# Four conditioned transformer layers on one core: wide layers with the next input transposed inside the output projection and scores on four array positions

## The diff under test

In the wide layers:

- The scores are issued in another order and with other destinations. The even head pair j of two writes as before, the odd one writes its two heads to the swapped halves of the partitions, so that four successive products lie on four array positions (row half, column half). Even pairs fill the first PSUM bank of psS and odd pairs the second, and both banks are announced at the end of the scores. The probability-value product reads the transposed probabilities in that new order.
- The two transposes of an input move from the head of the step (for tile t + 1) to the middle of the output projection (for tile t + 2). In layer 2 the projection is split in its two output chunks for that.
- VectorE modulates tile t + 2 and normalises tile t + 3 behind the q and k work of tile t + 1 and ahead of the addition (or gating) of the output of tile t, and no longer ahead of the softmax.
- ScalarE takes the first q chunk of tile t + 1 between the two exponentials of tile t (in layer 1 with its square), and the other chunks behind the second.

```diff
--- before.py
+++ after.py
@@ -350,15 +350,20 @@
             ready = {0: ("mask",), 1: ("e3",), 2: ("e2", "e3"), 3: ("mask",)}[L.li]
             after_all(pe, su["table"], [(L.s[r], t + 1) for r in ready] + [(L.s["sub1"], t)])
             if L.wide:
-                for j in range(HJ):
+
+
+                for i in range(HJ // 2):
                     for b in range(2):
-                        for hp in range(2):
-                            rows = slice(64 * hp, 64 * hp + 64)
-                            ins = nc.tensor.matmul(psS[rows, (2 * j + b) * N:(2 * j + b + 1) * N],
-                                                   L.qk[rows, j, b * N:(b + 1) * N],
-                                                   L.qk[rows, HJ + j, b * N:(b + 1) * N], start=True, stop=True)
-                    if j % 4 == 3:
-                        ins.then_inc(L.s[f"s{j // 4}"].sem, 1)
+                        for odd in range(2):
+                            at = wide_block(2 * i + odd, b) * N
+                            for hp in range(2):
+                                j = 2 * i + odd
+                                rows, half = slice(64 * hp, 64 * hp + 64), 64 * (hp ^ odd)
+                                ins = nc.tensor.matmul(psS[half:half + 64, at:at + N],
+                                                       L.qk[rows, j, b * N:(b + 1) * N],
+                                                       L.qk[rows, HJ + j, b * N:(b + 1) * N], start=True, stop=True)
+                            if i == HJ // 2 - 1 and b == 1:
+                                ins.then_inc(L.s[f"s{odd}"].sem, 1)
                 return
 
             for r in range(4):
@@ -373,6 +378,10 @@
                                                    L.qk[rows, KC + ch, b * N:(b + 1) * N], start=True, stop=True)
                 ins.then_inc(L.s[f"hr{r}" if r < 2 else f"s{r - 2}"].sem, 1)
 
+        def wide_block(j, b):
+
+            return (j % 2) * 8 + (j // 2) * 2 + b
+
         def narrow_block(r, ch, b):
 
 
@@ -413,15 +422,16 @@
 
 
             after_all(pe, su["table"], [(L.s["v"], t + 1), (L.s["pta"], t + 1)])
-            for j in range(HJ):
-                if j == 4:
+            for c in range(HJ):
+                odd, j = c // 4, 2 * (c % 4) + c // 4
+                if c == 4:
                     after_all(pe, su["table"], [(L.s["ptb"], t + 1)])
                 for b in range(2):
                     rows = slice(64 * b, 64 * b + 64)
                     for hp in range(2):
-                        h = 2 * j + hp
+                        h, half = 2 * j + hp, 64 * (hp ^ odd)
                         ins = nc.tensor.matmul(psO[64 * hp:64 * hp + 64, b * 512 + j * N:b * 512 + (j + 1) * N],
-                                               L.v[rows, h * 64:(h + 1) * 64], L.PT[rows, j, 64 * hp:64 * hp + 64],
+                                               L.v[rows, h * 64:(h + 1) * 64], L.PT[rows, c, half:half + 64],
                                                start=True, stop=True)
             ins.then_inc(L.s["pv"].sem, 1)
 
@@ -456,13 +466,13 @@
             if half == 1:
                 ins.then_inc(L.s["y"].sem, 1)
 
-        def pe_l2_y(pe, L, t):
+        def pe_l2_y(pe, L, t, q):
             after(pe, L.s["ote"], t + 1)
-            for q in range(KC):
-                for j in range(FJ):
-                    ins = nc.tensor.matmul(psP[:, q * P:(q + 1) * P], l2_wout[:, j, q * P:(q + 1) * P], L.oT[:, j, :],
-                                           start=(j == 0), stop=(j == FJ - 1))
-            ins.then_inc(L.s["y"].sem, 1)
+            for j in range(FJ):
+                ins = nc.tensor.matmul(psP[:, q * P:(q + 1) * P], l2_wout[:, j, q * P:(q + 1) * P], L.oT[:, j, :],
+                                       start=(j == 0), stop=(j == FJ - 1))
+            if q == KC - 1:
+                ins.then_inc(L.s["y"].sem, 1)
 
         def pe_l1_logits(pe, L, t):
             after(pe, L.s["x1e"], t + 1)
@@ -485,6 +495,7 @@
                     wide_qk(pe, L, 0, lambda: None)
                     pe_wide_v(pe, L, 0, 0)
                     pe_wide_v(pe, L, 0, 1)
+                    pe_transpose_x(pe, L, 1)
                     if L.li == 1:
                         pe_l1_turn(pe, L, 0)
                 else:
@@ -499,7 +510,7 @@
                     if L.li == 2 and behind:
                         pe_turn_out(pe, L, t - 1)
 
-                if ahead:
+                if ahead and not L.wide:
                     pe_transpose_x(pe, L, t + 1)
                 pe_scores(pe, L, t)
                 if behind and L.li != 2:
@@ -515,11 +526,14 @@
                     pe_wide_pv(pe, L, t)
                     if ahead:
                         pe_wide_v(pe, L, t + 1, 1)
+                    pe_wide_y = pe_l1_y if L.li == 1 else pe_l2_y
+                    pe_wide_y(pe, L, t, 0)
+                    if ahead >= 2:
+                        pe_transpose_x(pe, L, t + 2)
                     if L.li == 2:
-                        pe_l2_y(pe, L, t)
+                        pe_wide_y(pe, L, t, 1)
                         return
 
-                    pe_l1_y(pe, L, t, 0)
                     if ahead:
                         pe_l1_turn(pe, L, t + 1)
                     pe_l1_y(pe, L, t, 1)
@@ -790,6 +804,9 @@
                     dve_l1_qk(v, ch, L, 0, True)
                 else:
                     qk(v, ch, L, 0)
+                if L.wide:
+                    dve_modulate(v, ch, L, 1)
+                    dve_norm(v, ch, L, 2)
 
             def step(t, ahead, behind):
                 def gates_before():
@@ -800,10 +817,17 @@
                     if behind:
                         dve_l2_x(v, ch, L, t - 1)
 
+                def next_input():
+
+                    if ahead >= 2:
+                        dve_modulate(v, ch, L, t + 2)
+                    if ahead == 3:
+                        dve_norm(v, ch, L, t + 3)
+
                 ch.reset()
-                if ahead:
+                if ahead and not L.wide:
                     dve_modulate(v, ch, L, t + 1)
-                if ahead >= 2:
+                if ahead >= 2 and not L.wide:
                     dve_norm(v, ch, L, t + 2)
                 dve_softmax(v, ch, L, t)
                 if L.wide:
@@ -813,12 +837,14 @@
                         dve_l1_qk(v, ch, L, t + 1, ahead == 3, gates_before)
                     else:
                         gates_before()
+                    next_input()
                     dve_l1_x1(v, ch, L, t)
                 elif L.li == 2:
                     if ahead:
                         dve_l2_qk(v, ch, L, t + 1, x_before)
                     else:
                         x_before()
+                    next_input()
                     dve_l2_y(v, ch, L, t)
                 else:
                     if ahead:
@@ -850,22 +876,23 @@
             after(a, L.s[f"r{(i + 2) % 4}"], n if i < 2 else n + 1)
             nc.scalar.activation(L.sq[i % 2], L.qn[i], ACT.Square).then_inc(L.s[f"sq{i}"].sem, 1)
 
-        def act_qk(a, L, n):
-            if L.li == 1:
-                for i in range(4):
-                    after(a, L.s[f"i{i}"], n + 1)
+        def act_qk(a, L, n, chunks):
+
+            for i in chunks:
+                after(a, L.s[f"i{i}"], n + 1)
+                if L.li == 1:
                     after(a, L.s[f"t{i}"], n)
                     ps = (psW0 if i % 2 else psW1)[:, :].rearrange("p (a b) -> p a b", b=64)
                     nc.scalar.activation(L.qn[i], ps, ACT.Copy).then_inc(L.s[f"cp{i}"].sem, 1)
                     if i < 3:
                         act_l1_square(a, L, n, i)
-            if L.li == 2:
-                for i in (0, 2):
-                    after(a, L.s[f"i{i}"], n + 1)
+                else:
                     if i == 0:
                         after(a, L.s["s1"], n)
                     nc.scalar.activation(L.qk[:, 4 * i:4 * i + 4, :], psW1[:, :].rearrange("p (a b) -> p a b", b=P),
                                          ACT.Copy).then_inc(L.s[f"e{i}"].sem, 1)
+
+        ACT_QK = {0: (), 1: (0, 1, 2, 3), 2: (0, 2), 3: ()}
 
         def act_l1_turned(a, L, n, i):
 
@@ -918,7 +945,7 @@
                     narrow_o(t)
 
             def first():
-                act_qk(a, L, 0)
+                act_qk(a, L, 0, ACT_QK[L.li])
                 if L.li == 1:
                     act_l1_square(a, L, 0, 3)
                 act_v(a, L, 0)
@@ -931,8 +958,8 @@
                     nc.scalar.activation(E, E, ACT.Exp, scale=scale).then_inc(L.s[f"exp{i}"].sem, 1)
                     if i == 0 and behind:
                         finish(t - 1)
-                if ahead:
-                    act_qk(a, L, t + 1)
+                    if ahead:
+                        act_qk(a, L, t + 1, ACT_QK[L.li][1:] if i else ACT_QK[L.li][:1])
                 after(a, L.s["ta"], t + 1)
                 after(a, L.s["pv"], t)
                 psp = psP[:, :].rearrange("p (a b) -> p a b", b=P)
```

## The program it belongs to

```python
# layer 1
shift = silu(t) @ W_ada.T + b_ada
h = ln(x, ln1_g, ln1_b) + shift
qkv = (h @ Wqkv.T).reshape(b, n, 3, H, HD)            # H = 16, HD = 64
q = ln(qkv[:, :, 0].transpose(0, 2, 1, 3), qn_g, qn_b)
k = ln(qkv[:, :, 1].transpose(0, 2, 1, 3), kn_g, kn_b)
v = qkv[:, :, 2].transpose(0, 2, 1, 3)
attn = softmax(einsum('bhnd,bhmd->bhnm', q, k) / sqrt(HD))
x = x + einsum('bhnm,bhmd->bhnd', attn, v).transpose(0, 2, 1, 3).reshape(b, n, H * HD) @ Wout.T
# layer 2
x = x + g_msa * attention(modulate(layernorm(x), sh_msa, sc_msa), W_qkv, W_out, b_out)   # HEADS = 16, DH = 64
```

## Baseline

| | us |
|---|---|
| time, median of 3 runs | 3143.8 (3141.02 to 3148.51) |
| the profiled execution's own time | 3146.93 |
| its span in the trace | 3145.1 |
| TensorE matmul busy | 2813.3 (89%) |
| VectorE busy | 1723.7 (55%) |
| ScalarE busy | 916.6 (29%) |
| GpSimd busy | 332.6 (11%) |

### Profiler output for the unedited kernel

One profiled execution on the slowest core, in us unless ns is written; L12 is line 12 of the kernel. 1 busy time (PEld: TensorE's weight loads), 2 busy tenths in 40 slices (PEclk: granted clock), 3 DMA queues, 4 the chain that ended last, 5 costly groups with the idle time before them and its releaser, 6 DMA issues.

```text
span 3145.1 us, 68238 instructions
## 1 busy us (share of the span) xinstructions
PE 2813.3 (89%) x27492; PEld 2032.2 (65%) x27492; DVE 1723.7 (55%) x4229; ACT 916.6 (29%) x1647; POOL 332.6 (11%) x390
## 2 busy tenths in 40 slices
PE   7999699999999933998699999998997989979999
PEld 6788556666666631665588888885443877755555
DVE  5666677777777676231444444443333888842221
ACT  2333255555555500221122222222211233311110
POOL 1111001010010101232011111110000111100000
PEclk9999799999999955999799999998998899989999
DMA  5000000000000031342300000000000000000000
GB/s 184 0 0 0 8 17 27 24 23 27 20 27 20 18 114 50 85 126 47 109 0 0 0 0 0 0 0 1 0 0 0 1 0 0 0 1 14 14 14 14
DMA packets 62313, 77.40 MB, mean 25 GB/s; under 512 B 12640, under 2 KB 52064, under 8 KB 61728
## 3 DMA queue, kind: packets, MB, share of 16 engines
q1 hardware_dynamic: 56096, 67.88, 6.5%
q0 software_dynamic: 6144, 8.52, 1.4%
HBM read 59.33 MB, written 17.06 MB: 24 GB/s over the span
## 4 chain that ended last, share of the span: by engine, by line
PE 54%; DVE 29%; issue 9%; ACT 4%; DVEq 2%; DMA 1%; POOL 0%; SPq 0%; ACTq 0%; POOLq 0%
PE psS L1079 7%; PE psW L293 6%; PE psW L286 5%; DVE work L653 5%; PE psP L463 4%; PE psP L1052 4%; PE psP L1046 4%; PE psS L1073 4%; PE psO L1046 4%; PE psO L1052 3%; DVE work L655 2%; PE psO L408 2%; PE psP L455 2%; PE psO L326 2%; PE psP L392 2%
## 5 line engine op out<-in xcount | busy, mean ns | idle before, releaser
L293 PE MATMUL psW<-r,work 128*128 128x512 f32 (+1 forms) x1280 | 557.0, 567 | 5.5 <-DVE work L690 3.7
L286 PE MATMUL psW<-work,r 128*128 128x128 f32 x3072 | 388.2, 285 | 21.7 <-DVE work L642 16.1
L286 PEld LDWEIGHTS psW<-work,r 128*128 128x128 f32 x3072 | 366.2, 198 | 42.4 <-DVE work L642 31.0
L931 ACT ACTIVATE work<-work 128x512 f32<-128x512 f32 x256 | 161.2, 630 | 628.4 <-DVE work L655 628.4
L293 PEld LDWEIGHTS psW<-r,work 128*128 128x128 f32 x1280 | 225.4, 192 | 173.3 <-issue 156.9
L979 POOL TENSOR_TENSOR work<-work 128x512 f32<-128x512 f32 x128 | 130.7, 1042 | 1274.1 <-DVE work L664 1274.1
L1079 PE MATMUL psS<-r,work 128*128 128x256 f32 x1024 | 225.3, 381 | 6.1 <-DVE work L1149 5.3
L1079 PEld LDWEIGHTS psS<-r,work 128*128 128x128 f32 x1024 | 193.2, 190 | 36.0 <-DVE work L1149 6.1
L392 PE MATMUL psP<-consts,work 128*128 128x128 f32 x1024 | 153.1, 285 | 55.7 <-ACT work L931 50.0
L655 DVE TENSOR_TENSOR work<-psS,work 128x512 f32<-128x512 f32 x256 | 177.0, 692 | 16.3
L653 DVE TENSOR_REDUCE work<-psS 128x8 f32<-128x512 f32 x256 | 174.8, 683 | 11.5 <-PE psS L372 9.7
(11 more groups left out here) (194 smaller groups left out, 4236.9 us busy)
## 6 DMA issues: line engine op xcount, KB each, us to landing
r<-in_l_fc SPq DMA_DIRECT2D x16, 1024.0 KB
work<-mod_rows SPq DMA_DIRECT2D x64, 128.0 KB, 2.9
r<-in_l_w SPq DMA_DIRECT2D x2, 3072.0 KB, 14.6
x<-in_x SPq DMA_DIRECT2D x8, 512.0 KB, 10.0
gather_table<-work SPq DMA_DIRECT2D x32, 128.0 KB, 1.8
moe_sum<-work SPq DMA_DIRECT2D x32, 128.0 KB, 1.7
x<-moe_sum SPq DMA_DIRECT2D x4, 1024.0 KB, 9.4
out<-x SPq DMA_DIRECT2D x8, 512.0 KB, 2.9
```

The lines of the kernel that those rows point to most:

```text
L286: ins = nc.tensor.matmul(ps[:, q * P:(q + 1) * P], w[:, k, lo + q * P:lo + (q + 1) * P], L.hT[:, k, :], start=(k == 0), stop=(k == KC - 1))
L293: ins = nc.tensor.matmul(ps[:, 0:width], L.hT[:, k, :], w[:, k, lo:lo + width], start=(k == 0), stop=(k == KC - 1))
L931: nc.scalar.activation(E, E, ACT.Exp, scale=scale).then_inc(L.s[f"exp{i}"].sem, 1)
```

## A guess before measuring

TensorE was taken to bound both wide layers. Shorter scores and removed waits were to save 40 us in layer 2, and shorter scores less a loss 20 us in layer 1: 3143.8 - 40 - 20 = 3084 us, range 3066 to 3104.

## Timing with the edit

The edit saved 2.5% of the run time.

| | before | after |
|---|---|---|
| time, median of 4 runs, us | 3146.16 (3141.02 to 3149.45) | 3066.84 (3064.80 to 3068.72) |
| ratio after / before | | 0.9749, 95% interval 0.9732 to 0.9766 |
| profiled execution's own time, us | 3146.93 | 3064.80 |

What follows compares the result with a forecast made beforehand.

Steps and rivals of the forecast that it cites:

- TensorE bounds both layers: Both wide layers: TensorE is the limit, busy 647.6 of 670 us in layer 1 and 589.9 of 600 us in layer 2.
- The scores fall from 2.08 to 1.16 us, as the probability-value product has it: Scores, both layers: on four array positions they take as long as the same-shaped probability-value product, 0.92 us less per tile.
- The terms add up: Whole sum: score and wait savings add, 1.29 us a tile or 40 us in layer 2, plus 20 us in layer 1.
- Layer 2's waits, 0.22 and 0.15 us: Layer 2: TensorE's waits for the modulation (0.22 us) and ScalarE's first q copy (0.15 us) both go.
- Layer 1 loses 0.3 us because the second exponential comes later: Layer 1: copy and square (1.2 us) delay the second exponential and VectorE's chain; 0.3 us net lost, 0.6 of 0.92 stays.
- The transposes only move, and in layer 1 they cover part of a delay: Two input transposes: no gain in layer 2; in layer 1, moved ahead of the turn, they cover 0.38 us.
- The modulation and norm fit under the second half of the output projection: Output projection, some 3.7 us whole: VectorE's modulation and norm fit under its second half, so nothing new should wait there.
- All positions finish together, so the softmax starts late: Slow side: both softmax halves start at the scores' end; at 1.5 us a tile and no gain, 3150 us; slower 0.02.

## Afterwards

### Why the prediction was right in its range and too small in its sum

The forecast was 60 us faster and the kernel became 79 us faster. Its 3066.84 us lie only 0.8 us inside the fast end of the stated range (3066 to 3104), so that they fell inside is partly luck: the gain of a tile was 0.34 us too small in layer 2 and 0.53 us too small in layer 1. The runs side by side, us:

| scores on | first chunk copy | next input | time |
|---|---|---|---|
| two positions | late | head of the step | 3144.7 to 3146.2 (before) |
| four | late | head of the step | 3146.09 |
| four | early | head of the step | 3121.85 |
| four | late | inside the output projection | 3080.66 |
| two | early | inside the output projection | 3120.27 |
| four | early | inside the output projection | 3066.84 (after) |

**Main cause.** TensorE is the limit of layer 2 and of the part of layer 1 in which the scores lie. The change takes 0.9 us of scores off each of 64 tiles, and it removes the waits that would have eaten this gain. With the scores put back on two positions and all else kept, the kernel took 3120.27 us, so 53 of the 79 us are the four positions (57 of 82 by the profiled executions). With the four positions alone it took 3146.09 us, 1.0001 of before, so they are worth nothing until VectorE's modulation and ScalarE's first chunk copy come early enough. The rest, 24 us by the kernel with two positions against the 3144.7 us of before on the same chip, is old waits that went, 0.71 us a tile in layer 2, and idle time that the moved transposes fill, 0.21 us a tile in layer 1. No run had two positions with only one of the two moves, so how these 24 us divide between the input and the chunk copy isn't shown.

**TensorE bounds both layers.** Right for layer 2, where it was busy for 589.9 of 600 us before and the time followed its order of work. In layer 1 it leaves out one stretch. From the transposes of the probabilities to the turn (TensorE's transposes of the scaled q and k) every kernel here takes 7.63 to 7.68 us, whatever TensorE does between them, and the turn starts 0.83 us after VectorE's scaling of q and k begins. So in that stretch ScalarE's last square and VectorE's root chain set the time, as far as these spacings show; the scores lie outside it, which is why they could still gain their 0.91 us.

**The scores fall from 2.08 to 1.16 us, as the probability-value product has it.** Right: the records show 1.16 us, and start to start 1.09 us where it was 2.01. With two positions in the new order and the new PSUM banks they took 2.01 us again, so it is the positions. The Trainium skill's page TensorEngine Tiling (Array Packing), under Key Properties, says that different tiles can load weights and multiply in parallel, and under Overview that four 64x64 tiles exist. By that rule, as an estimate, twice as many positions could halve the scores at best. The trace agrees, with a factor of 2.01 / 1.09 = 1.84.

**The terms add up.** They were summed as if each stood alone (0.92 us per tile for the positions, the waits beside them). The total came near only because all parts were made together. Alone, the 57 us of the positions (0.92 us in 62 tiles) came out as 0: in layer 2 the wait for the modulation grew from 0.22 to 1.14 us, by just what the scores had lost, and in layer 1 a recorded wait of 0.29 us for the modulation and one of 0.16 us for the chunk copy appeared, which weren't in the trace of before; by the spacing of starts they cost 0.76 us. A sum of the separate gains would have credited the moved transposes and modulation with 0.29 us a tile in layer 2 and 0.22 us in layer 1, some 16 us; with short scores they are worth 55 us (3121.85 us with them put back). The early chunk copy depends on the rest too: it was worth 14 us with the input moved (3080.66 us without it) and 24 us with the input at the head of the step (3146.09 against 3121.85 us).

**Layer 2's waits, 0.22 and 0.15 us.** The mechanism was right, the size wrong: a term of 0.37 us per tile measured 0.71. That is also what the tile with two positions and all else changed saves, 19.67 - 18.96. The prediction read the idle time on the matmul rows. The spacing of starts shows the real cost, because a matmul's recorded end lies later than the moment when the next could have begun (the scores' records last 2.08 us, and with nothing to wait for the next product begins 2.01 us after their start): from the start of the scores to the projection it is 2.30 us before, against 2.01 for the same scores without the wait (the run with two positions), which is 0.29; from the two transposes between the projection groups (1916.90) to the second group (1917.43) it is 0.53 before and 0.22 after (1857.98 to 1858.20), which is 0.31; another 0.11 lies in that group's pace behind its wait (3.68 us before and 3.57 after, from its start to what follows). In all a tile saved 19.67 - 18.04 = 1.63 us, of which 0.92 are the scores. The missing 0.34 us in 31 tiles is 10.5 us, and layer 2 gained 49.5 us, not 40. The weight loads' rows come nearer here, 0.35 and 0.39 us at the same two places:

```profile
1913.22 3.65 PEld L286 LDWEIGHTS psW<-work,r 128*128 128x128 f32 x32 [0.35 <-DVE work L642]
...
1917.43 1.75 PEld L286 LDWEIGHTS psW<-work,r 128*128 128x128 f32 x15 [0.39 <-ACT work L867]
```

They aren't a measure by themselves: in layer 1 the loads show 0.24 us idle before most of the 128x512 products, where nothing is waited for, and 0.52 us before the turn, where the starts show a gap of 0.32 us.

**Layer 1 loses 0.3 us because the second exponential comes later.** Wrong, and this is the step that failed. The exponential did come later, 915.31 - 913.36 = 1.95 us behind the first where it had been 916.42 - 915.09 = 1.33 (ScalarE, layer 1, first the kernel before, then after):

```profile
915.09 0.63 ACT L931 ACTIVATE work<-work 128x512 f32<-128x512 f32 x1 [4.60 <-DVE work L655]
...
916.42 0.63 ACT L931 ACTIVATE work<-work 128x512 f32<-128x512 f32 x1 [0.42 <-DVE work L655]
```

```profile
913.36 0.63 ACT L958 ACTIVATE work<-work 128x512 f32<-128x512 f32 x1 [3.58 <-DVE work L669]
...
915.31 0.61 ACT L958 ACTIVATE work<-work 128x512 f32<-128x512 f32 x1
```

But VectorE's root chain (the sums of squares of q and k, the reciprocal root and the scaling) doesn't wait for it. Its last input is ScalarE's last square, which stands behind the copies of the transposed probabilities, so TensorE's own transposes pace it: the square starts 1.69 us and the scaling 6.82 us behind them, with the chunk early or late. With the chunk put late again a tile of layer 1 lasted 20.96 us and not less than the 20.87 us of the full change, and the kernel took 3080.66 us. The early chunk isn't a cost: it is worth 14 us, 0.09 us a tile in layer 1 and 0.37 us in layer 2.

**The transposes only move, and in layer 1 they cover part of a delay.** In layer 2 they only move. In layer 1 there was no delay to cover, and the prediction left no gain for them. There they now stand in a gap of 0.32 us before the turn, in which TensorE had waited for the first scaled q (from the output projection's first half to the turn it is 2.04 us before and after), and the place where they stood gives back 0.22 us. A tile of layer 1 saved 0.91 + 0.22 = 1.13 us where 0.6 was forecast: 30.7 us over the layer, against 20.

**The modulation and norm fit under the second half of the output projection.** Right: VectorE's modulation and norm of layer 2 end at 1853.01 us, ahead of the end of the output projection (the next scores start at 1853.21), and its work on that projection's result follows at once (1853.32). No new wait of TensorE appeared.

**All positions finish together, so the softmax starts late.** This was named as the way to the slow side. It did start only at the end of the scores, and no wait came of it: TensorE transposes the probabilities some 7.5 us later in either layer, and by the traces GpSimd had finished them 1.3 us (layer 1) and 1.5 us (layer 2) ahead of that.

### What to carry to other kernels

Before crediting a shorter piece of work, look for what the next piece waits for besides it and when that is ready: here the modulated input was ready 2.3 us after the start of the scores, so scores shorter than that gained nothing until the modulation moved. Read the cost of a wait of TensorE from the spacing of starts, against the same work where nothing is waited for, and not from the matmuls' idle time alone: 0.37 us of recorded idle time cost 0.71 us here. And before forecasting that a delayed instruction delays a chain, find the last input of that chain: here it came behind the transposes of the probabilities, so 0.6 us of delay in an exponential changed nothing.

### What the runs showed of the hardware

The score products on four positions write two row halves of the array to the same PSUM bank in turn, and their 64 records took 1.09 us start to start; the probability-value product, whose row halves write different banks, took 1.09 to 1.10 us. Under Gotcha 1, TensorEngine Tiling (Array Packing) in the Trainium skill says that different row tiles can't access one PSUM bank at the same time. No cost of it shows in these numbers; whether the products of one bank really overlapped can't be told from them.
